# Decoder layer on eight cores: queries copied unscaled with their root mean square as the scale of the exponential, the last product in high and low parts, new orders

**Trace summary.** The page is one execution under the profiler, slowest core; times in us unless marked ns, Lnnn a source line. Parts: engine busy times, 40 slices in busy tenths (PEclk is TensorE's granted clock), DMA queues, the critical chain, the costliest instruction groups (busy, mean ns, idle before and its releaser), DMA issues.

```text
span 147.5 us, 2752 instructions; the slowest of 8 cores (145.6 to 147.5 us)
## 1 busy us (share of the span) xinstructions
PE 135.6 (92%) x761; PEld 107.8 (73%) x761; DVE 126.6 (86%) x253; ACT 100.8 (68%) x347; POOL 87.0 (59%) x99
## 2 busy tenths in 40 slices
PE   5857879999999898999899999999999999999992
PEld 5744566565886666887688888877778888878991
DVE  0535999998897779999999998989999999899962
ACT  3101998998815957898886698999774969567220
POOL 7400639975364247839449469679668289833330
PEclk9999999999999999999999999999999999999999
DMA  4999999999600369950977680008008071560002
GB/s 114 231 274 334 344 331 333 304 329 296 260 0 0 121 237 262 284 242 9 318 284 278 256 278 7 2 0 284 0 4 284 0 240 44 118 247 0 0 0 71
DMA packets 4622, 25.89 MB, mean 176 GB/s; under 512 B 640, under 2 KB 896, under 8 KB 1920
## 3 DMA queue, kind: packets, MB, share of 16 engines
q1 hardware_dynamic: 4608, 25.73, 53.2%
HBM read 25.46 MB, written 0.26 MB: 174 GB/s over the span
## 4 chain that ended last, share of the span: by engine, by line
PE 43%; DVE 25%; issue 8%; DMA 8%; ACT 6%; POOL 6%; SPq 1%; DVEq 0%; ACTq 0%; POOLq 0%
DMA raw_kv<-in_x_wkv 8%; DVE wq_lo L225 4%; PE ps_y L1359 3%; PE ps_y L1362 3%; PE ps_y L1360 3%; DVE a_max L789 3%; DVE kv_lo L225 2%; ACT wq_hi L546 2%; PE ps_q L1281 2%; POOL wq_lo L225 2%; PE ps_q L1284 2%; PE ps_q L1282 2%; POOL q_rms L342 2%; PE ps_kv L1259 2%; DVE pT_lo L852 2%
## 5 line engine op out<-in xcount | busy, mean ns | idle before, releaser
L225 POOL TENSOR_TENSOR wo_lo<-raw_wo,wo_hi 128x512 fp32r<-128x512 f32 x15 | 20.7, 1392 | 11.6 <-ACT wo_hi L546 5.3
L524 ACT ACTIVATE p<-ps_s,neg_max 128x256 f32<-128x256 f32 x32 | 14.9, 479 | 7.5 <-DVE neg_max L839 7.5
L546 ACT ACTIVATE wq_hi<-raw_wq 128x512 fp32r<-128x512 f32 x28 | 17.6, 659 | 0.0
L225 DVE TENSOR_TENSOR wq_lo<-raw_wq,wq_hi 128x512 fp32r<-128x512 f32 x24 | 16.5, 708 | 0.7 <-ACT wq_hi L546 0.7
L1281 PE MATMUL ps_q<-wq_hi,xT_hi 128*128 128x512 f32 x32 | 13.7, 429 | 0.9 <-DVE q_raw L829 0.4
L546 ACT ACTIVATE wo_hi<-raw_wo 128x512 fp32r<-128x512 f32 x22 | 13.5, 656 | 0.0
L1284 PE MATMUL ps_q<-wq_lo,xT_hi 128*128 128x512 f32 x32 | 12.7, 397 | 0.0
L847 DVE TENSOR_TENSOR p<-p,inv 128x512 f32<-128x512 f32 x16 | 12.2, 761 | 0.5
L1282 PE MATMUL ps_q<-wq_hi,xT_lo 128*128 128x512 f32 x32 | 12.5, 392 | 0.0
L1359 PE MATMUL ps_y<-wo_hi,oT_hi 128*128 128x512 f32 x28 | 12.2, 434 | 0.0
L225 DVE TENSOR_TENSOR wo_lo<-raw_wo,wo_hi 128x512 fp32r<-128x512 f32 x17 | 12.0, 722 | 0.0
(11 more groups left out here) (255 smaller groups left out, 452.8 us busy)
## 6 DMA issues: line engine op xcount, KB each, us to landing
raw_wq<-in_x_wq SPq DMA_DIRECT2D x8, 1024.0 KB, 7.1
raw_wo<-in_x_wo SPq DMA_DIRECT2D x8, 1024.0 KB, 6.1
raw_kv<-in_x_wkv SPq DMA_DIRECT2D x4, 1024.0 KB, 15.0
a_wq<-in_a_wq SPq DMA_DIRECT2D x2, 512.0 KB, 10.4
a_wo<-in_a_wo SPq DMA_DIRECT2D x1, 1024.0 KB, 20.7
a_wkv<-in_a_wkv SPq DMA_DIRECT2D x1, 512.0 KB, 5.7
raw_kv<-in_q SPq DMA_DIRECT2D x1, 512.0 KB, 3.9
raw_kv<-in_q_scale SPq DMA_DIRECT2D x1, 512.0 KB, 4.8
```

The costliest lines, as they stand in the source:

```text
L225: eng.tensor_tensor(low[:, c, :], raw[kind][j % SETS[kind]][:, c, :], f32(high[:, c, :]), ALU.subtract).then_inc(lo_ok[kind][c], 1)
L524: e = act.activation(p[:, g, :], ps_s[h][:, g % 2 * KV:(g % 2 + 1) * KV], ACT.Exp, bias=neg_max[:, j, g:g + 1], accum_out=total[:, j, g:g ...
L546: weights_high(act, lambda out, src: act.activation(out, src, ACT.Copy), kind, j, c)
```

**Starting point.**

| what | value |
|---|---|
| time, median of two runs | 161.13 us |
| time of the profiled execution | 149.56 us |
| its span, slowest core | 147.5 us |
| spans of the 8 cores | 145.6 to 147.5 us |
| granted TensorE clock, all cores | 0.998 to 1.0 |

**Task.**

```python
x = x + self_attention(layernorm(x))              # 32 heads of 16, 8 key heads, causal
x = x + cross_attention(layernorm(x), ctx)        # below
x = x + layernorm(x) @ dequantised(q4, scale).T + bias

def cross_attention(latents, context):            # 32 query heads of 128, 8 key/value heads
    kv = concatenate([context, latents])          # 256 rows
    q, k, v = latents @ Wq, kv @ Wk, kv @ Wv
    q = q * rsqrt(mean(q * q) + eps) * q_norm_w    # per row and head
    k = k * rsqrt(mean(k * k) + eps) * k_norm_w
    probs = softmax(q @ k.T / sqrt(128))
    return (probs @ v) @ Wo
```

**Change tried.** Six things:

- `queries_scaled` on VectorE is gone. ScalarE copies the raw queries from `ps_q` to `q_raw` (`queries_copied`) and takes the squares from there.
- The scores are then of unscaled queries. VectorE's maximum goes to `raw_max`, is multiplied by `q_rms` (`maximum_scaled`), and the exponential is taken with `scale=q_rms`.
- The last weights `w` are split into high and low parts, the last rows too, and the last products are three fp32r matmuls each instead of a plain fp32 one.
- The column sums of `w` are split as well, and the column means are two fp32r matmuls instead of a plain fp32 one.
- The work that goes with it: four high and four low parts of `w`, one high and one low of the sums, two low parts of the last rows.
- The lists of calls of all engines and the order of the weight loads are new. 21 high parts of the weights are still made by VectorE and 28 low parts by GpSimd.

```diff
+            def queries_copied(j):
+                act.wait_ge(q_ps, j + 1)
+                wait(act, qT_ps, j)
+                wait(act, q_mean_ok, j)
+                act.activation(q_raw[:], ps_q[:], ACT.Copy).then_inc(q_ok, 1)
+
             def queries_squared(j):
-                act.wait_ge(q_ps, j + 1)
+                act.wait_ge(q_ok, j + 1)
                 wait(act, q_mean_ok, j)
                 for g in range(XG):
-                    e = act.activation(q_squares[:, g, :], ps_q[:, g * XD:(g + 1) * XD], ACT.Square, scale=XD ** -0.5,
+                    e = act.activation(q_squares[:, g, :], q_raw[:, g * XD:(g + 1) * XD], ACT.Square, scale=XD ** -0.5,
                                        accum_out=q_mean[:, j, g:g + 1])
...
                     e = act.activation(p[:, g, :], ps_s[h][:, g % 2 * KV:(g % 2 + 1) * KV], ACT.Exp, bias=neg_max[:, j, g:g + 1],
-                                       accum_out=total[:, j, g:g + 1])
+                                       scale=q_rms[:, j, g:g + 1], accum_out=total[:, j, g:g + 1])
...
-            def queries_scaled(j):
-                dve.wait_ge(q_rms_ok, j + 1)
-                wait(dve, qT_ps, j)
-                dve.tensor_tensor(q_raw[:].rearrange("p (g d) -> p g d", g=XG), ps_q[:].rearrange("p (g d) -> p g d", g=XG),
-                                  q_rms[:, j, :].unsqueeze(2).broadcast_to([P, XG, XD]), ALU.mult).then_inc(q_ok, 1)
...
             def maximum(j, h):
                 dve.wait_ge(s_ps, 2 * j + h + 1)
-                dve.tensor_reduce(neg_max[:, j, 2 * h:2 * h + 2], ps_s[h][:].rearrange("p (g k) -> p g k", g=2), AX.X, ALU.max,
-                                  negate=True).then_inc(max_ok, 1)
+                dve.tensor_reduce(raw_max[:, j, 2 * h:2 * h + 2], ps_s[h][:].rearrange("p (g k) -> p g k", g=2), AX.X, ALU.max,
+                                  negate=True).then_inc(raw_max_ok, 1)
+
+            def maximum_scaled(j, h):
+                two = slice(2 * h, 2 * h + 2)
+                dve.wait_ge(raw_max_ok, 2 * j + h + 1)
+                dve.wait_ge(q_rms_ok, j + 1)
+                dve.tensor_tensor(neg_max[:, j, two], raw_max[:, j, two], q_rms[:, j, two], ALU.mult).then_inc(max_ok, 1)
...
+            def sums_high():
+                act.wait_ge(w_sums_ok, 3)
+                act.activation(sums[0][:], w_sums, ACT.Copy).then_inc(sums_hi, 1)
...
+            def sums_low():
+                dve.wait_ge(sums_hi, 1)
+                dve.tensor_tensor(sums[1][:], w_sums, f32(sums[0][:]), ALU.subtract).then_inc(sums_lo, 1)
+
+            def last_rows_low(half):
+                dve.wait_ge(fxT_hi, half + 1)
+                rows = (ps_t, ps_o)[half][:, 0:2 * S].rearrange("p (c s) -> p c s", c=2)
+                dve.tensor_tensor(xT[1][:, 2 * half:2 * half + 2, :], rows, f32(xT[0][:, 2 * half:2 * half + 2, :]), ALU.subtract).then_inc(fxT_lo, 1)
...
             def column_means():
-                pe.wait_ge(w_sums_ok, 3)
+                pe.wait_ge(sums_hi, 1)
                 pe.wait_ge(kT_lo, PAIRS * T)
-                pe.matmul(ps_kv[:], ones[:], w_sums, start=True, stop=True).then_inc(means_ps, 1)
+                pe.matmul(ps_kv[:], ones[:], sums[0][:], start=True, stop=False)
+                pe.wait_ge(sums_lo, 1)
+                pe.matmul(ps_kv[:], ones[:], sums[1][:], start=False, stop=True).then_inc(means_ps, 1)
...
             def last_products(half, pair):
-                pe.wait_ge(fxT_ok, pair + 1)
-                pe.wait_ge(centred_ok, C)
-                for i in (2 * pair, 2 * pair + 1):
-                    first = F_CHUNKS[i] * D + half * D // 2
-                    mm = pe.matmul(f_bank(half), f_xT[:, i, :], w[:, first:first + D // 2], start=i == 0, stop=i == C - 1)
+                pe.wait_ge(fxT_hi, pair + 1)
+                chunks = [(i, F_CHUNKS[i]) for i in (2 * pair, 2 * pair + 1)]
+                for i, c in chunks:
+                    pe.wait_ge(lo_ok["f"][c], 1)
+                    for weights in parts["f"][0]:
+                        pe.matmul(f_bank(half), xT[0][:, i, :], weights[:, c, half_of(half)], start=i == 0 and weights is parts["f"][0][0], stop=False)
+                pe.wait_ge(fxT_lo, pair + 1)
+                for i, c in chunks:
+                    mm = pe.matmul(f_bank(half), xT[1][:, i, :], parts["f"][0][0][:, c, half_of(half)], start=False, stop=i == C - 1)
```

The new orders, from the lists of the loads, of ScalarE, of VectorE's tail and of TensorE:

```diff
+            load_weights("wq", 0)
             load_self_output()
-            load_weights("wq", 0)
+            load_weights("wq", 2)
             load_weights("wq", 1)
-            load_weights("wq", 2)
+            load_weights("wo", 1)
             load_weights("wo", 0)
+            load_weights("wq", 3)
+            load_weights("wq", 4)
             load_last_weights()
-            load_weights("wq", 3)
-            load_weights("wo", 1)
-            load_weights("wq", 4)
             load_weights("wq", 5)
...
             last_output_low(1)
-            weights_centred(1)
-            weights_centred(2)
+            low("f", 0, 1)
+            low("f", 0, 0)
             last_residual(0)
-            weights_centred(3)
+            low("f", 0, 2)
             last_residual(1)
+            last_rows_low(0)
+            last_residual(2)
             row_stats(2, 0)
-            last_residual(2)
             row_stats(2, 1)
             row_moments(2)
+            last_rows_low(1)
...
             queries(1, 0)
             queries(1, 1)
+            cross_scores(0, 0)
+            cross_scores(0, 1)
             queries(1, 2)
             queries(1, 3)
-            cross_scores(0, 0)
             keys_values(6, 0)
-            cross_scores(0, 1)
-            keys_transposed(5)
             keys_values(6, 1)
             keys_values(6, 2)
+            cross_probs_transposed(0, 0)
+            queries_transposed(1)
             keys_values(6, 3)
...
             cross_scores(7, 0)
             cross_scores(7, 1)
+            project_output(5, 0)
             project_output(5, 1)
-            column_means()
             project_output(5, 2)
```

More of the change, by code:

```diff
@@ L117, in decoder_layer @@
         kT, v = split("kT", [P, XKVH, T, S]), split("v", [P, XKVH, T, XD])
-        neg_max, total, inv = (sb(n, [P, XKVH, XG]) for n in ("neg_max", "total", "inv"))
+        raw_max, neg_max, total, inv = (sb(n, [P, XKVH, XG]) for n in ("raw_max", "neg_max", "total", "inv"))
         p = sb("p", [P, XG, KV])
@@ L134, in decoder_layer @@
         w_sums = scale[:, 0:D]
-        f_bias, col_means = used[2][:, 0:D], used[2][:, D:2 * D]
-        x_bias, f_xT = xn, xnT
+        f_bias, x_bias = used[2][:, 0:D], xn
+        sums = [placed(f"sums_{x}", kv_at[2] + (2 + n) * D * 4, [P, D], F32R) for n, x in enumerate(("hi", "lo"))]
         F_CHUNKS = (0, 2, 1, 3)
@@ L144, in decoder_layer @@
             "x_in tab_in a_wkv_in a_wq_in0 a_wq_in1 a_wo_in ctx_in packed_in scale_in bias_in out_stored")
-        raw_in = {k: signals(" ".join(f"{k}_in{i}" for i in range(SETS[k]))) for k in SETS}
+        raw_in = {k: signals(" ".join(f"{k}_in{i}" for i in range(SETS[k]))) for k in raw if k != "f"}
         hi_ok = {k: signals(" ".join(f"{k}_hi{c}" for c in range(C))) for k in SETS}
@@ L403, in _ @@
             self_tables()
+            mask_made()
             low("kv", 0, 3)
-            low("kv", 0, 1)
             self_probs(0)
             self_probs(1)
+            key_rms(0)
             self_probs(2)
-            key_rms(0)
-            low("kv", 1, 1)
+            low("kv", 1, 2)
             self_probs(3)
@@ L592, in _ @@
             exps(4)
+            high("kv", 2, 2)
+            keys_high(0)
             exps(5)
-            keys_high(0)
             exps(6)
@@ L635, in _ @@
[L635 to L645, removed]
+            high("wq", 2, 0)
+            high("wo", 0, 3)
+            probs(0, 0)
+            probs(0, 1)
+            queries_copied(1)
+            high("wq", 3, 2)
+            queries_squared(1)
@@ L646, in _ @@
+            probs_high(0, 0)
+            probs_high(0, 1)
+            keys_squared(6)
+            queries_high(1)
+            values_high(6)
+            keys_high(5)
+            high("wq", 4, 0)
+            high("wo", 0, 0)
+            high("wq", 4, 3)
+            queries_copied(2)
+            high("wo", 1, 0)
+            probs(1, 0)
             queries_squared(2)
[L647 to L650, removed]
             probs(1, 1)
-            high("wq", 4, 0)
@@ L669, in _ @@
[L669 to L672, removed]
+            queries_copied(3)
+            output_high(0)
+            high("wq", 4, 2)
+            high("wo", 1, 3)
+            high("wo", 1, 2)
+            high("wq", 5, 1)
+            probs(2, 0)
+            high("wq", 5, 0)
+            output_high(1)
+            probs(2, 1)
+            queries_squared(3)
+            probs_high(2, 0)
+            high("wo", 2, 0)
+            queries_high(3)
@@ L673, in _ @@
+            high("wo", 2, 2)
+            high("wq", 5, 2)
```

(253 more changed lines are left out.)

360 lines of the change are left out of this document (172 added, 188 removed).

**Forecast.** The prediction took TensorE to bound the second half, with VectorE and ScalarE nearly full before. It summed 1.5 + 0.4 + 0.5 = 2.4 us off 161.13 us to 158.7 us, 80% range 155.8 to 161.8 us.

**Outcome.** The kernel now needs 2.2% more time.

The changed kernel is slower. Compared with executions of the kernel before on the same chip its time is 1.0224 of it, 95% interval 1.0131 to 1.0318. In microseconds: 152.9 against 149.6 (medians). The 161.13 us that stood before the prediction came from executions of another kind: of both kernels some executions take 159 to 162 us, those of the changed kernel with the granted clock of some of its cores at 0.83, and only executions without that are compared.

The account below looks back on a forecast made before the run.

Parts of the forecast that it names:

- the price of the product: VectorE's 16 tiny products of maxima, each at the 0.16 us of a same-size reciprocal, cost 2.5 us.
- VectorE even: On VectorE, 8 x 0.69 us of scaling go; products (2.5 us) and low parts come; busy time ends about even.
- TensorE as the bound: Second half: TensorE bounds the kernel, the chain of waits staying on it from 102 us to the tail.
- The strongest way to the other side: Maxima wait for GpSimd's power and one VectorE step, ScalarE copies per head; 0.2 us in each of 16 halves: 162 us.
- TensorE's savings: On TensorE, column means save 0.4 us and last products 0.6 us, of which 0.5 us is counted.
- Its gaps: TensorE's idle time before 100 us: new orders and the earlier free query bank bring back 1.5 us.

Follow-up runs that it names:

- both parts of the change: Query part plus last product and column means in parts, added to the kernel before in its old orders but for the tail: 165.63 us, ratio 1.1078.
- the query part alone: Only raw query copies, products of maxima and dropped query scaling, added to the kernel before in its old orders: 160.22 us, ratio 1.0708.

**Why the prediction was wrong.**

The prediction was that the kernel gets 2.4 us faster; it became 2.2% slower (1.0224 of before, 1.0131 to 1.0318), 3.3 us.

**The main cause is the multiplication of the maxima by the root mean square, 16 instructions of two elements per partition on VectorE.** With that multiplication alone left out of the changed kernel it took 147.86 us instead of 152.9 us, 1% less than the kernel before (0.99, 0.9826 to 0.9973). It costs 5.0 us and so outweighs all that the rest of the change brings.

**The step that failed: the price of the product.** The prediction put 0.16 us on each, the time of a reciprocal of the same size, 2.5 us in all, and so called VectorE even. Measured, they took 0.43 us in the mean and up to 1.24 us, 6.9 us in all, and VectorE's busy time rose from 126.6 to 132.7 us; without them it was 126.5 us. 80 of 128 products on the eight cores ended within 23 ns of the end of a GpSimd instruction that had started before them. The kernel before shows what was overlooked. Its normalisation of the probabilities, a product of two SBUF tensors, was held already: 16 of 128 on the eight cores took 1.05 to 1.45 us instead of 0.69 us, and each ended 0.55 us after a GpSimd subtraction that had started before it. The tile view, and one of them in VectorE's timeline; the subtraction that it met ended at 104.01 us:

```profile
L847 DVE TENSOR_TENSOR p<-p,inv x16: 691/691/1440, 63.1 to 132.9; 128x512 f32<-128x512 f32 x16
...
103.12 1.44 DVE L847 TENSOR_TENSOR p<-p,inv 128x512 f32<-128x512 f32 x1
```

Its scaling of the queries, which reads PSUM, ran in the middle of a GpSimd subtraction without harm; here VectorE's, then GpSimd's timeline of before:

```profile
111.45 0.69 DVE L829 TENSOR_TENSOR q_raw<-ps_q,q_rms 128x512 f32<-128x512 f32 x1 [0.30 <-POOL q_rms L342]
```

```profile
111.39 1.29 POOL L225 TENSOR_TENSOR wo_lo<-raw_wo,wo_hi 128x512 fp32r<-128x512 f32 x1
```

The change swaps eight such instructions of 0.69 us, never held (0.69 us at most), for sixteen whose operands all lie in SBUF, right behind a maximum where GpSimd is nearly always at work: 14 of 16 started during a GpSimd instruction, and 10 of these were held by it. Of the other four, three met one with only 0.1 us left and one met a power of GpSimd's, which held nothing in either kernel. The reciprocal was no fair price, since reciprocals were never held (0.17 us at most).

How the 5.0 us divide between being held (4.5 us of VectorE's time) and the instructions' own 2.4 us is not settled. With each product made by two one-column instructions, which were never held, the kernel took 151.95 us, 0.9 us less, but these took 5.4 us of VectorE (16 x 0.34). If the time follows the busy time of these instructions as in these two kernels (4.1 us of time for 5.4 us, 5.0 for 6.9, that is about 0.74), 16 products that nothing holds would cost 1.8 us, and the holding costs 3.2 us; that is an estimate. A multiplication by a constant in the same place, meant to part the two, was held as well (1.26 us at most), and the kernel took 152.69 us.

**The step that was left out: the exponential itself.** Its scale became one value per row. Its mean went from 479 to 562 ns, 32 times, 2.7 us of ScalarE that the prediction did not count; ScalarE's busy time rose by 9.0 us, where about 8 us had been counted without them. With a constant as the scale the changed kernel took 150.67 us, 2.2 us less. It is the second cost.

**TensorE as the bound: no longer true.** The prediction took TensorE to set the pace from 102 us on, as its chain showed. In the changed kernel only 16% of the chain is TensorE's, instead of 43%. With VectorE near full from 45 us on, each held product delays the exponential, the probabilities and TensorE's transposes; the exponentials waited 8.5 us for the product, 3.2 us for the maximum in the kernel without the product, and 7.5 us for the maximum in the kernel before. The strongest way to the other side did name this path, the maxima waiting for GpSimd and one more step on VectorE, but as a queue for the root mean square; VectorE stood idle for only 0.3 us before all 16 products, and what was met was GpSimd's subtractions holding VectorE's instruction itself.

**TensorE's savings: right. Its gaps: only in part shown.** The tail of the last block took 5.43 us instead of 5.93 us, the 0.5 us that were counted. The column means took 0.69 us instead of 1.02 us of TensorE, 0.3 us of the 0.4 us counted. TensorE's busy time from 45 to 60 us rose from 13.56 to 14.94 us, but from 75 to 105 us it fell from 29.59 to 27.80 us. The kernel without the product lies 1% (about 1.6 us) below the kernel before although it still pays for the slower exponential; but it also lacks 16 instructions that the forecast had paid for. With 1.8 us added for products that nothing holds and 2.2 us taken off for the exponential it would take about 147.5 us, 2.1 us below the kernel before. That is an estimate, it takes the parts to add up, and so the forecast gain of 2.4 us is plausible and not shown: the changed kernel with the queries scaled as before was not run.

**The new orders are no cause of the loss; they are what keeps it small.** With both parts of the change in the orders of before the kernel took 165.63 us, with the query part alone in those orders 160.22 us.

**The level.** The absolute range, 155.8 to 161.8 us, was built on 161.13 us, and the two kernels are compared at 149.6 and 152.9 us. So it lies above both times; what the steps above are judged by is the forecast change of 2.4 us.

**What to carry to other kernels.**

Before a small VectorE instruction is put between two engines that wait for each other, look at what GpSimd does at that moment and where the instruction's operands lie. Here a product of two SBUF tensors, two elements wide, stood until GpSimd's subtraction ended, up to 1.24 us, while a reciprocal of the same size, and larger instructions with an input in PSUM, ran through. A large instruction of the same form that varies in the trace of before (0.69 to 1.44 us here) is the warning to look for. Price a new instruction by a row of the same form, operands included, and not by one of the same size. And when a constant operand of an activation becomes one per row, count 0.09 us for each.

**What the runs showed of the hardware.**

- Which VectorE instructions were held by a running GpSimd instruction depended on form and not on size. Held: product of two SBUF tensors, 128x2, up to 1.24 us; multiplication of one SBUF tensor by a constant, 128x2, up to 1.26 us. Not held in the same places: multiplication by a per-row value, 128x1, 0.22 us at most; reciprocal, 128x2, 0.17 us at most; reductions and subtractions that read PSUM, 0.69 us at most.
- It also depended on what GpSimd ran. In the kernels before and after, over all cores, VectorE's products, additions and subtractions of two SBUF tensors started 200 times while a GpSimd instruction of 128x512 or 128x1024 had over 0.25 us left, and all 200 were held, by 0.12 us or more. They started 192 times while one of GpSimd's powers of 128x4 or less (up to 1.6 us long) had over 0.25 us left, and none lasted more than 0.06 us beyond the shortest of its shape: a product of 128x2 took 0.15 us with 0.95 us left, a subtraction of 128x512 0.68 us with 1.5 us left. Nor did GpSimd's additions of 128x4 hold any, in 9 cases with over 0.7 us left. Whether the small size or the operation lets VectorE through was not parted, and the spans of GpSimd's instructions are rough in the profile.
- Being held shows as busy time and not as idle time. VectorE's 132.7 us contain 4.5 us in which the products did nothing, and the list of waits has no entry for it; the spread of the durations (146/489/1235 ns) and their common ends with GpSimd's instructions give it away.
- Two multiplications of one column each took 0.34 us together, more than twice the 0.16 us of one of two columns that met no GpSimd instruction.
